# Casting the down weights in DRAM: from a schedule spread over the key/query and gate/up parts to one mostly in the key/query part

## The diff under test

Before, each of the ring's pieces 6 to 25 is followed by one cast of the down weights, and after that every third piece of the gate/up part by one, up to 44. After, each of pieces 6 to 25 is followed by two casts (40 in all), and the last four follow pieces 30, 35, 40 and 45, early in the gate/up part. What is transferred, the casts of the output weights, the ring and all other engines' code stay as they were.

```diff
@@ -790,9 +790,10 @@
                     piece_used(gpsimd, i - NSLOT)
                     load_piece(i)
                     if i < NSLOT + 20:
-                        cast_down(i - NSLOT)
-                    elif i < NSLOT + 20 + 72 and i % 3 == 0:
-                        cast_down(20 + (i - NSLOT - 20) // 3)
+                        cast_down(2 * (i - NSLOT))
+                        cast_down(2 * (i - NSLOT) + 1)
+                    elif i < P_F + 20 and i % 5 == 0:
+                        cast_down(40 + (i - P_F) // 5)
                     if P_F <= i < P_F + 80 and i % 5 == P_F % 5:
                         cast_output((i - P_F) // 5)
```

## The computation

```python
xn = _layernorm(x)                                   # (8, 2048, 2048)
# attention on xn
q, k, v = xn @ Wq.T, xn @ Wk.T, xn @ Wv.T            # 16, 4, 4 heads of 128
q, k = _rope(_rms_norm(q, q_norm_w), _rms_norm(k, k_norm_w))
Rq, Rk = xn @ Wrq.T, xn @ Wrk.T                      # 12 heads of 32
bias = Rq @ Rk^T * graph_scale                       # 4 of the 12 heads made symmetric, 4 without bias
s = softmax(causal(q @ k^T / sqrt(128) + bias)) @ v  @ Wo.T
# feed-forward on xn, INTER = 5632
hdn = silu((xn @ gate_w.T) * gate_s) * ((xn @ up_w.T) * up_s)
g = silu((hdn @ down_w.T) * down_s)
return x + s * g
```

## The kernel as it stood

| what | value |
| --- | --- |
| time, median of 3 runs | 2703.79 us (2700.98 to 2730.23) |
| profiled execution: time, span of the slowest core (core 7) | 2707.23 us, 2705.7 us |
| spans of the 8 cores | 2678.2 to 2705.7 us |
| busy: TensorE, VectorE, ScalarE | 2634.7 (97%), 1631.0 (60%), 949.9 (35%) us |
| `wd_b<-wd` casts: first and last start | 126.4 and 879.0 us |
| key/query part; gate/up part of the first half of the tokens | about 135 to 440 us; about 440 to 1015 us |
| TensorE busy from 406 to 1015 us, core 7 | 591.05 of 609.00 us |
| queue of GpSimd, queue of SyncE: share of 16 DMA engines' time | 42.8%, 14.8% |

### Its profile

How to read it: one execution, slowest core, us unless ns; L and a number is a source line. 1 busy time by engine, 2 the same in 40 slices (tenths; PEclk the granted TensorE clock), 3 DMA queues, 4 the chain that set the end, 5 groups by cost and what they waited for, 6 DMA issues and landing times.

```text
span 2705.7 us, 39889 instructions; the slowest of 8 cores (2678.2 to 2705.7 us)
## 1 busy us (share of the span) xinstructions
PE 2634.7 (97%) x12634; PEld 1180.2 (44%) x12634; DVE 1631.0 (60%) x2169; ACT 949.9 (35%) x1392; POOL 296.6 (11%) x558
## 2 busy tenths in 40 slices
PE   6999999999999999999999999999999999999998
PEld 3444444344444444444444444444444344443443
DVE  6778885444444446778544444446777245787884
ACT  3455655222222221010222222220011865666770
POOL 0000000111111002221000000012221000000000
PEclk9999999999999999999999999999999999999999
DMA  8966564788878645454545454445458558433237
GB/s 237 243 120 123 109 124 104 122 134 132 139 113 128 116 98 184 150 160 137 110 85 93 80 94 86 86 94 167 137 160 206 162 139 249 128 116 125 81 103 217
DMA packets 150737, 364.73 MB, mean 135 GB/s; under 512 B 24840, under 2 KB 61960, under 8 KB 147720
## 3 DMA queue, kind: packets, MB, share of 16 engines
q0 software_dynamic: 66208, 242.26, 42.8%
q1 hardware_dynamic: 84328, 119.93, 14.8%
HBM read 454.40 MB, written 78.64 MB: 197 GB/s over the span
## 4 chain that ended last, share of the span: by engine, by line
PE 87%; DMA 4%; DVE 3%; DVEq 2%; issue 2%; ACT 2%; ACTq 0%; SPq 0%; POOL 0%; POOLq 0%
PE c_ps L1119 47%; PE d_ps L1228 19%; PE w_ps L1370 6%; PE sc L1285 4%; PE o_ps L1328 4%; PE fin L1370 2%; PE vps L1058 1%; PE sm_ps L1345 1%; DMA ring<-wu 1%; ACT pt L1513 1%; DMA sp_q<-uout 1%; PE sc L1275 1%; PE sc L1268 1%; DVEq L1774 1%; DMA xt<-x 1%
## 5 line engine op out<-in xcount | busy, mean ns | idle before, releaser
L1119 PE MATMUL c_ps<-xs,sset 128*128 128x512 bf16 x2256 | 525.1, 382 | 15.4 <-DVE c_ps L1814 15.0
L1513 ACT ACTIVATE pt<-sc,st_bneg 128x1024 bf16<-128x1024 f32 (+1 forms) x320 | 298.2, 983 | 165.8 <-PE sc L1275 82.6
L1119 PEld LDWEIGHTS c_ps<-xs,sset 128*128 128x128 bf16 x2256 | 220.9, 98 | 288.5 <-issue 32.0
L1775 DVE TENSOR_TENSOR sset<-ring 128x1024 bf16<-128x1024 bf16 x202 | 138.6, 686 | 322.4 <-DMA ring<-wu 158.1
L1119 PE MATMUL c_ps<-xs,ring 128*128 128x512 bf16 x1448 | 332.8, 382 | 0.0
L1119 PE MATMUL c_ps<-xn,ring 128*128 128x512 bf16 x1184 | 285.9, 385 | 2.9 <-ACT uhat L1596 2.2
L1119 PE MATMUL c_ps<-xn,sset 128*128 128x512 bf16 x1184 | 280.8, 381 | 0.0
L1614 ACT ACTIVATE sg<-c_ps,c_f 128x512 f32<-128x512 f32 x172 | 113.6, 686 | 413.6 <-PE c_ps L1119 392.2
L1228 PE MATMUL d_ps<-bring,aring 128*128 128x512 bf16 x1056 | 228.6, 379 | 0.0
L1119 PEld LDWEIGHTS c_ps<-xs,ring 128*128 128x128 bf16 x1448 | 142.6, 98 | 173.6 <-issue 11.7
L1802 DVE TENSOR_TENSOR c_ps<-c_ps,vbuf 128x512 f32<-128x512 f32 x114 | 79.7, 699 | 196.2 <-ACT c_ps L1551 196.2
(11 more groups left out here) (165 smaller groups left out, 3124.4 us busy)
## 6 DMA issues: line engine op xcount, KB each, us to landing
ring<-wg POOLq DMA_DIRECT2D x88, 512.0 KB, 7.6
ring<-wu POOLq DMA_DIRECT2D x88, 512.0 KB, 7.5
bstr<-wd_b POOLq DMA_DIRECT2D x176, 256.0 KB, 4.2
oring<-sp_o POOLq DMA_DIRECT2D x64, 512.0 KB, 5.5
wd_b<-wd POOLq DMA_DIRECT2D x44, 512.0 KB, 11.1
xt<-x SPq DMA_DIRECT2D x16, 1024.0 KB, 7.1
xw<-x SPq DMA_DIRECT2D x64, 256.0 KB, 4.1
y<-xw SPq DMA_DIRECT2D x64, 256.0 KB, 3.1
```

The source lines that it names most:

```text
L1119: mm = tensor.matmul(psum_bank(product_bank(s, name)), product_weights(s, name, ec), product_tokens(s, name, ec), start=(name in ("P1", "P ...
L1513: scalar.activation(pt[:, (k % 3) * 2048 + a * 1024:(k % 3) * 2048 + a * 1024 + n], sc[:, a * 1024 + lo:a * 1024 + lo + n], AF.Exp, bias=b ...
L1775: vector.tensor_tensor(out, a, b, op).then_inc(fW, 1)
```

## Timing with the edit

The edit cost 1.9% of the run time.

The kernel after took 2751.83 us (median), the kernel before 2702.39 us beside it. The ratio is 1.0186, with a 95% interval of 1.0151 to 1.0221: slower by about 50 us. In some executions of any of these kernels the cores of one half of the chip, or of both, are granted a lower clock and take longer; the ratios compare the other executions alone, while the medians are over all. The profiled execution took 2750.22 us, its slowest core (core 4) 2748.7 us; the spans of the eight cores lie between 2728.6 and 2748.7 us. Lines behind the edit count one higher than before: L1119 is now L1120, L1851 is L1852.

The account below looks back on a forecast made before the run. TensorE was taken to bound the kernel before and after the change, with VectorE behind it. From 2704 us, 8 us gained in the gate/up part and 6 us lost at `uout` gave 2702 us, range 2687 to 2724 us.

Parts of the forecast that it names:

- The buffer `uout`: Key/query part: write plus store takes 14.1 us against a 13.5 us step; at most 12 us lost, 6 us taken.
- the DMA price: Gate/up window: 18 issues at a DMA share of 0.82 of 67 us, about 3.1 us for each transfer.
- the landing time of a store: Key/query part: with the queue busy nearly always, each store out of `uout` should come near 11.2 us.
- The ring loads: Key/query part: they still fit with five more casts per 68 us, DMA share rising from 0.56 to about 0.79.
- The gain of the gate/up part: Gate/up part: two TensorE stalls near 615 and 745 us go, about 5 us each, with some clock: about 8 us.
- The strongest way to the other side: Key/query part: stores of 13 us make `uout`'s loop 15.9 us, time about 2744 us; slower by over 1%: chance 0.11.

## Review

### Why the prediction was wrong

The forecast was 2702 us, practically no change: a gain of 8 us in the gate/up part and a loss of 6 us at the buffer `uout` in the key/query part. Measured were 2751.83 us against 2702.39, a ratio of 1.0186 (1.0151 to 1.0221).

The main cause: the second cast behind each ring piece fills the DMA engines in the key/query part (a share of 0.91 to 0.95 of their time from 203 to 406 us on core 4, against 0.56 to 0.62 before on core 7), and the small stores that share those engines land later. Two waits hang on such stores: TensorE lost 30.7 us to the one and 18.8 us to the other in the mean of the eight cores.

**The buffer `uout`: the place was right, its size was wrong.** VectorE writes the heads of each step into one buffer, and may do so again only once its stores have landed. The forecast had them land within about 11.2 us, which with the write made 14.1 us against a step of 13.5, for a loss of at most 12 us of which slack was to hide half. In the kernel after, the stores on the critical chain took up to 18.4 us, VectorE waited 60.1 us for them (12.5 before), and TensorE lost 26.8 to 37.5 us behind it on the eight cores, 30.7 in the mean. From one ring piece to the next a step took 15.65 us in the mean of 20 steps (core 4) against 13.76 before. When VectorE waited only for a transfer of one row out of the buffer, while stores of the full size read another one, the kernel took 2719.84 us (one execution), about 30 us less with the same full-size transfers in the queues. The same edit in the kernel before changed nothing (ratio 1.0003, 0.9985 to 1.0022). The room was smaller than the forecast saw, too: its step of 13.5 us was read on core 7, whose clock was granted at 0.93 to 0.95 from 203 to 406 us; on cores 0 to 3 of the same profile, at 1.00, a step took 13.06 to 13.23 us.

**The relation store: not in the forecast.** In the first steps the store of the relations (`sp_rqu<-rsec`) sits in SyncE's queue behind a copy of 4 MB of tokens to DRAM. Four casts instead of two now start before the two have landed. On core 4 after the copy took 40.7 us, against 28.6 on core 7 before, and the store behind it 34.35 us instead of 12.67; ScalarE waited up to 24.7 us for it, and TensorE lost 13.2 to 22.4 us (18.8 in the mean; at most 4.6 before). The longer copy is only a part of it: on cores 1, 2 and 7 the copy took 26.8 to 30.5 us, much as before (28.6 to 30.8), and yet the store took 25.2 to 27.1 us and TensorE lost 13.2 to 15.1 us. With one cast instead of two behind the first two pieces alone, the kernel took 2734.89 us, ratio 1.0125 instead of 1.0186.

With both taken away together, the kernel took 2705.05 us, ratio 1.0019 (1.0009 to 1.0029). So these two waits, with the lower clock that came with them, carry nearly all of the 50 us.

**The step that failed is the one from the DMA price to the landing time of a store.** The forecast read about 3.1 us of all 16 DMA engines for each transfer of GpSimd's queue in a window of the gate/up part, kept that price for five more casts in 68 us, came to a DMA share of 0.79, and took 11.2 us as what a store would need at that share. The price was near right for the kernel before, and it was no error to use it for casts as well as for ring loads. There, on core 7, a ring load (252.70 to 256.59 us) took 3.7 us of the 16 engines and the cast behind it in the queue (256.59 to 261.00 us) 3.0 us; in 130 such pairs on the eight cores, split in the order of the queue, it was 3.6 and 3.1 us in the mean. For the first pair:

```profile
q0 software_dynamic: 133, 0.52, 94.7%
```

```profile
q0 software_dynamic: 155, 0.52, 68.9%
```

(Packets, MB, share of the 16 engines' time in the stretch.) What grew is the engine time of every transfer of that queue. From 135 to 406 us, first the kernel before (core 7), then the kernel after (core 4):

```profile
q0 software_dynamic: 5804, 21.56, 49.4%
```

```profile
q0 software_dynamic: 7167, 26.11, 75.4%
```

For a transfer, which is 0.52 MB in this count, that is 3.3 us before and 4.1 us after. With `uout` freed, from 203 to 338 us (core 7, 14.01 MB at 86.4%), it is 4.4 us, and there the share of all queues was 0.99 to 1.01, and not 0.79. In the kernel after it was 0.91 to 0.95 although the steps had been slowed. The bound of 11.2 us for a store was close to the longest store of the kernel before (11.6 us), and no row showed that it would hold in a fuller stretch: it did not.

The Trainium skill, in "DMA: Bandwidth & Descriptors", section "Queues, rings and completion order", says that each DMA engine goes round-robin, packet by packet, between the queue rows for which it has work. The trace agrees in direction: SyncE's stores are slowed by what GpSimd's queue has waiting, although they are never behind it in one queue (median 8.9 us before and 10.5 us after, from 135 to 406 us). It does not show that the stores keep a fixed share of the engines: single ones took 18.4 us.

**The ring loads: right, but for a reason not seen.** The forecast said that the loads would still fit. In the kernel after they do, since the waits at `uout` slow the steps down. With these waits away, VectorE waited for ring loads (20.2 us in the key/query part on core 7), and TensorE behind it 5.6 to 10.2 us. The loads did not fit at full pace.

**The gain of the gate/up part: right.** From the issue of ring piece 29 to the first load of a down block passed 540.8 us in the mean of the eight cores before, and 531.9 us after: 8.9 us, where 8 were forecast. The stretch from 744 to 812 us, which had lost 5.3 us and ran at a granted clock of 0.95, is full and at 1.00. But piece 29 was issued 54 us later, so the gain is small beside the loss.

**The clock follows the waits, and has a price of its own.** In the kernel after it was granted at 0.82 to 0.90 from 135 to 203 us and at 0.90 to 1.00 from 203 to 406 us over the cores, windows in which TensorE had waited. With the same casts and no wait at `uout` it was 1.00 on all eight cores from 203 to 338 us. On cores 0 to 3, which had been granted 1.00 from 203 to 406 us before, 20 steps took 42 us longer, and TensorE's waits behind VectorE grew by 28 us; the other 14 us are, by an estimate from these rows, matmuls at the lower clock. On cores 4 to 7 of the kernel before it had been 0.92 to 0.95 in the same stretch although TensorE was busy nearly throughout, and no run shows why.

**The strongest way to the other side** named the wait at `uout` with stores of 13 us and gave 2744 us. That was right on where the larger part of the loss lies, and should have had a far higher chance than 0.11. That it was also close in time is in part luck: it put 48 us on the wait at `uout`, where 20 steps took 37 us longer in the mean of the cores (15.28 us each, from 13.43), and it lacked the relation store.

Still open: why the engine time of a transfer grows in a fuller stretch, and how the casts and the stores share an engine packet by packet, and so why some stores take 9 and others 18 us.

### What to carry to other kernels

Take a DMA price that was read from a kernel with gaps in its DMA time as a lower bound: the same 0.52 MB took 3.3 us of the 16 engines before the change, 4.1 us after it and 4.4 us with the engines busy throughout. A bound on a store's landing that was read beside gaps does not hold where they are filled (11.6 us at most before, 18.4 us after). Read a step's length where the clock is granted in full, as that is where it has the least room. Before filling gaps in the DMA time of a stretch, list the buffers whose reuse waits for a store, with store time plus write time against the step, and any large copy ahead of a small store that somebody waits for; a loop that uses most of its step has no room for traffic on another queue. Where the share comes to about 1, expect a wait that was hidden to come out once the first one is mended, as the wait for ring loads did here.

### What the runs showed of the hardware

- A cast of 1 MB of f32 from DRAM to DRAM took no more of the DMA engines' time than a load of the same size into SBUF: 3.0 us of all 16 beside 3.7 us in the kernel before (core 7, 252.70 to 261.00 us).
- The engine time of these transfers grew with the DMA share of the stretch: 3.3 us at 0.56 to 0.63, 4.1 us at 0.70 to 0.95, 4.4 us at 0.99 to 1.01.
- With the engines busy throughout, a cast landed 31.5 us after its issue in the median (with `uout` freed, 135 to 406 us, 11.1 in the kernel before), and the stores of the other queue after 15 us instead of 8.9: here a queue's own backlog delayed it far more than the other queue's did.
